# A wait for the previous group's landing at the head of each group of scatters in a fused graph and mixture-of-experts layer

## The chip, the cores and the metric

The kernel runs on one core of a Trainium2 chip. The metric is device time in microseconds (us), the median of the executions that were timed. One further execution was recorded by the profiler, and every row below comes from it.

## What is computed

The reference applies a graph layer to 128 graphs of 128 nodes and 128 features, and then a mixture-of-experts layer to the 16,384 rows that come out. Cut to what matters (`_rmsnorm`, `_gnn` and `_moe` stand for the reference's inner functions):

```python
agg = epsilon * xn + einsum('bnm,bmd->bnd', adj, xn)       # xn = layernorm(x)
h   = silu(_rmsnorm(agg @ W1 + b1, rms_weight))            # 128 -> 512
x   = x + h @ W2 + b2                                      # 512 -> 128
u   = layernorm(x)
top_v, top_i = top_k(u @ gate_w + gate_b, 2)               # 2 of 16 experts
moe = sum over the two: softmax(top_v) * (relu(u @ w1[e] + b1[e]) @ w2[e] + b2[e])
out = x + (layernorm(u + moe) * gamma + beta)
```

## The kernel before

Each engine has its instruction stream written out by hand, and the streams meet in semaphores. There are two stages.

**The front** works in 32 groups of four graphs (`GB = 4`, `NG = 32`). A step `t` of each engine holds pieces of several groups, at fixed offsets. For group g, ScalarE writes the normalised rows into the buffer `rows` (L768, in its step g+2); PE transposes them (L592), ScalarE copies the transposes out (`ut`, L795), PE makes the gate's logits (L629), VectorE picks two experts and works out the target row of each token (`slot_i`, L1101, in step g+3), and ScalarE writes the gate's tanh into the rows (L799, in step g+3). Then GpSimd sends the group's rows to the DRAM table `dispatched` with eight scatters (L493), one for each of four graphs and two experts; a scatter moves 128 rows of 132 floats. All of `rows`, `slot_i` and the semaphores `scattered` are rings of three, so ScalarE's L768 for group g waits until all eight scatters of group g-3 have landed. VectorE's L1082 adds to the adjacency blocks in each step. SP loads the coming groups in the same steps and also stores zeros into `results` (L359, 26 stores of 704 KB).

GpSimd's function `step` is the one that is changed. At the head of a group it waits for `slot_done` and `tanh_done` of that group. After four of the eight scatters (`BURST = 4`) it waits until these four have landed. It has no wait between the last four of one group and the first four of the next. "Four in a row" below means four scatters that are sent with no landing awaited between them.

**The tiles.** Rows of the same expert are taken in tiles of 256 (143 tiles). SP loads the first twelve tiles once 22 groups are scattered and a first list of tiles is made; the lists for all others need the counts of group 31. From tile 15 on (`FIRST`, `all_dispatched`) the loads wait for the landing of every scatter. Further on GpSimd gathers each token's two results with indirect DMAs (L517), and the other engines normalise and store them.

The order on PE is fixed: step 32, tile 0, step 33, tile 1, step 34, tile 2, the totals, then the tiles in order.

Of the kernel before, what the change touches and what calls it, by code (L numbers as in the profile page):

```python
# [6 lines left out]
GB = 4  # L7
# [5 lines left out]
TOPK = 2  # L13
# [7 lines left out]
RING = 3  # L21
# [25 lines left out]
def gnn_moe(nc, x, adj_t, eps, w1, b1, rms_w, w2, b2, gate_w, gate_b, w_exp, w2_exp, b2_exp, gamma, beta, out):  # L47
# [9 lines left out]
    with ctx:  # L57
# [6 lines left out]
        def ring_of(name, n):  # L64
            return [sem(f"{name}{k}") for k in range(n)]
# [174 lines left out]
        scattered = ring_of("scattered", RING)  # L240
# [46 lines left out]
        def count(i, n, per=1, each=RING):  # L287
            return per * n if i is None else i * (per * each) + per * n

        def has(i, g, n=NG):  # L290
            return i is not None or 0 <= g < n

        def pipeline(eng, step, first, lead, turns, last, each=RING):
            for t in range(first, lead):
                step(None, t)
            with eng.Fori(0, turns) as i:
                for k in range(each):
                    step(i, lead + k)
            for t in range(lead + turns * each, last):
                step(None, t)  # L300
# [7 lines left out]
        def moe_of(g):  # L308
            k = g % RINGM
            part, k = (room, k) if k < ROOM_M else (more_room, k - ROOM_M)  # L310
            n = GB * TOPK * D
            return part[:, k * n:(k + 1) * n].rearrange("p (j c d) -> p j c d", j=GB, c=TOPK)
# [139 lines left out]
        @block.gpsimd  # L452
        def _(pool):
            nc.gpsimd.memset(ident[:], 0.0).then_inc(ini, 1)
            nc.gpsimd.memset(ln_eps[:], LN_EPS).then_inc(made, 1)
            nc.gpsimd.memset(ln_eps4[:], 4 * LN_EPS).then_inc(made, 1)
            nc.gpsimd.memset(ones_f[:], 1.0).then_inc(made, 1)
            pool.wait_ge(ini, 1)
            nc.gpsimd.affine_select(out=ident[:], in_=ident[:], compare_op=ALU.not_equal, fill=1.0, base=0,
                                    pattern=[[-1, P]], channel_multiplier=1).then_inc(made, 1)  # L460
            nc.gpsimd.memset(ones_b[:], 1.0).then_inc(made, 1)

            nc.gpsimd.memset(before[:], 0.0).then_inc(ini2, 1)
            nc.gpsimd.memset(rows[:], 0.0).then_inc(ini2, 1)
            nc.gpsimd.memset(pad[:], 0.0).then_inc(ini2, 1)
            nc.gpsimd.memset(carry[:, RING - 1], 0.0).then_inc(made2, 1)
            nc.gpsimd.iota(iota_e[:], pattern=[[1, E]], base=0, channel_multiplier=0).then_inc(made2, 1)
            nc.gpsimd.iota(base_i[:], pattern=[[CAP, E]], base=0, channel_multiplier=0).then_inc(made2, 1)
            nc.gpsimd.iota(above_i[:], pattern=[[CAP, E]], base=CAP, channel_multiplier=0).then_inc(made2, 1)
            nc.gpsimd.memset(tout[:], 0.0).then_inc(made2, 1)  # L470
            nc.gpsimd.iota(iota_ti[:], pattern=[[P, 2]], base=0, channel_multiplier=1).then_inc(made2, 1)
            pool.wait_ge(ini2, 3)
            nc.gpsimd.affine_select(out=before[:], in_=before[:], compare_op=ALU.is_gt, fill=-1.0, base=0,
                                    pattern=[[1, P]], channel_multiplier=-1).then_inc(made2, 1)
            for values, full, back in ((cap_t[:], CAP_T, (1 - E) * CAP_T), (jump[:, 1], 1, 1 - E)):
                nc.gpsimd.memset(values[:, :, 0:E - 1], float(full)).then_inc(made2, 1)
                nc.gpsimd.memset(values[:, 0:NS - 1, E - 1:E], float(back)).then_inc(made2, 1)
                nc.gpsimd.memset(values[:, NS - 1:NS, E - 1:E], float(full)).then_inc(made2, 1)
            nc.gpsimd.memset(hot[:], 0.0).then_inc(made2, 1)
            pool.wait_ge(made2, N_MADE2)  # L480

            def step(i, t):
                g = t - 3
                if has(i, g):
                    k = g % RING
                    pool.wait_ge(slot_done, count(i, g + 1))
                    pool.wait_ge(tanh_done, count(i, g + 1))
                    pool.nop(nofuse=True)
                    for n in range(GB * TOPK):
                        if n and n % BURST == 0:  # L490
                            pool.wait_ge(scattered[k], count(i, g // RING, 16 * GB * TOPK, 1) + 16 * n)
                            pool.nop(nofuse=True)
                        nc.gpsimd.indirect_dma_start(  # L493
                            dispatched, bass.IndirectOffsetOnAxis(slot_i[:, k, n:n + 1], 0),
                            rows[:, k, n // TOPK, n % TOPK, :], None).then_inc(scattered[k], 16)

            pipeline(pool, step, *P1)

            pool.wait_ge(x1_done, NG)
            pool.wait_ge(need_done, 2)  # L500
            _, needs = nc.values_load_multi_w_load_instructions(
                need[0:1, :], engines=[mybir.EngineType.Pool], min_val=FIRST, max_val=NT + LAG)
            for g in range(NG):
                if g == 0 or g in SEGS:
                    pool.wait_ge(t_out, needs[len([c for c in SEGS if c <= g])])
                if g % PG == 0:
                    pool.wait_ge(place_done, g // PG + 1)
                if g >= RINGM:
                    pool.wait_ge(p_n, g - RINGM + 1)
                if 1 <= g < MIXED:  # L510
                    pool.wait_ge(moe_in[(g - 1) % RINGM], 16 * GB * TOPK * ((g - 1) // RINGM + 1))
                pool.nop(nofuse=True)  # L512
                for n in range(GB * TOPK):
                    if g < MIXED and n and n % BURST == 0:
                        pool.wait_ge(moe_in[g % RINGM], 16 * (GB * TOPK * (g // RINGM) + n))
                        pool.nop(nofuse=True)
                    nc.gpsimd.indirect_dma_start(  # L517
                        moe_of(g)[:, n // TOPK, n % TOPK, :], None, results,
                        bass.IndirectOffsetOnAxis(place[:, g, n:n + 1], 0)).then_inc(moe_in[g % RINGM], 16)
# [854 lines left out]
```

## Time and profile before

| | |
|---|---|
| median of 3 runs | 972.8 us (972.49 to 979.54) |
| the profiled execution | 971.85 us, of which the profile's span is 970.0 us |
| mean granted TensorE clock | 0.904 |
| busy in the span | PE 775.7, VectorE 602.7, ScalarE 551.6, GpSimd 508.6 us |
| GpSimd's 256 scatters (L493) | first at 69.98 us, last at 464.92 us |

Times in the rows count from the start of the span. The profile's span and the execution's time differ by 1.85 us that lie around the span.

### The profile page before, as it was taken

The page shows a single profiled execution, that of the slowest core. Times are in us where ns is not written, and L with a number is a line of the kernel's source. Part 1 is how long each engine was busy: PE and PEld are TensorE (multiplying, and loading weights), DVE is VectorE, ACT ScalarE, POOL GpSimd, SP SyncE. Part 2 cuts the span into 40 slices and gives each one's busy share as a digit, 9 for nine tenths or more (in the row PEclk, how much of TensorE's full clock was granted, in tenths as well). Part 3 has the DMA queues.
Part 4 walks back from the last instruction along what each step waited for, and adds up shares of the span by engine and source line. Part 5 has one row for each costly group of instructions (what it writes and reads, how often), then busy time and mean ns, then how long its engine had stood idle before and what let it go on. Part 6 is the DMA issues. An engine that isn't in the chain of part 4 may idle for free. (4 is left out here: it accounts for less than half of the span.)

```text
span 970.0 us, 16629 instructions
## 1 busy us (share of the span) xinstructions
PE 775.7 (80%) x3649; PEld 511.0 (53%) x3650; DVE 602.7 (62%) x2164; ACT 551.6 (57%) x1123; POOL 508.6 (52%) x539
## 2 busy tenths in 40 slices
PE   5999999999999899848789999999886976864000
PEld 3455555555555455426567777777664665643000
DVE  2678888888888767745556666767654443534233
ACT  2799999999999969862223334454432333323121
POOL 2005666666666656666103545544445554467774
PEclk9999999999999989977889999999988888877555
DMA  5354444444444311143656667787765555654222
GB/s 158 119 199 146 146 149 147 147 147 147 147 146 146 128 44 45 45 112 99 179 144 172 182 182 199 202 219 209 221 170 143 167 160 165 165 147 121 72 81 78
DMA packets 136661, 140.59 MB, mean 145 GB/s; under 512 B 18323, under 2 KB 112291, under 8 KB 136358
## 3 DMA queue, kind: packets, MB, share of 16 engines
q1 hardware_dynamic: 117750, 102.67, 35.3%
q0 software_dynamic: 16384, 34.11, 12.3%
q10 hardware_dynamic: 2480, 3.34, 1.0%
q14 instruction: 37, 0.30, 0.1%
q8 instruction: 10, 0.16, 0.1%
HBM read 74.57 MB, written 65.49 MB: 144 GB/s over the span
## 5 line engine op out<-in xcount | busy, mean ns | idle before, releaser
L493 POOL DMA_INDIRECT dispatched<-rows,slot_i x256 | 251.0, 981 | 207.5 <-issue 134.7
L517 POOL DMA_INDIRECT work<-results,place x184 | 180.4, 981 | 192.8 <-DMA work<-results,place 66.9
L824 ACT ACTIVATE hid<-bank,wts 128x256 f32<-128x256 f32 x286 | 120.0, 471 | 283.0 <-PE bank L664 283.0
L664 PE MATMUL bank<-tut,wts 128*128 128x256 f32 x572 | 164.7, 414 | 48.7 <-DVE tut L1220 43.2
L679 PE MATMUL bank<-w_all,hid 128*128 x1144 | 176.7, 301 | 0.0
L1242 DVE SCALAR_TENSOR_TENSOR tout<-bank,gate,tin 128x128 f32<-128x128 f32 x274 | 83.6, 346 | 126.6 <-PE bank L679 123.2
L679 PEld LDWEIGHTS bank<-w_all,hid 128*128 128x128 f32 x1144 | 148.4, 203 | 18.6 <-issue 3.1
L664 PEld LDWEIGHTS bank<-tut,wts 128*128 128x128 f32 x572 | 107.0, 208 | 63.1 <-DVE tut L1220 46.7
L543 PE MATMUL bank<-agg,w_sb 128*128 128x512 f32 x256 | 125.0, 611 | 0.0
L558 PE MATMUL bank<-work,w_sb 128*128 128x512 f32 x256 | 118.3, 605 | 3.8 <-ACT work L809 3.8
L517 POOL DMA_INDIRECT rows<-results,place x72 | 70.3, 977 | 51.2 <-issue 27.0
L1116 DVE SCALAR_TENSOR_TENSOR work<-bank,b_sb,rms_b 128x512 f32<-128x512 f32 x128 | 87.7, 742 | 10.0 <-PE bank L543 9.2
L809 ACT ACTIVATE work<-work,rms_sb 128x512 f32<-128x512 f32 x128 | 84.6, 710 | 0.4
L558 PEld LDWEIGHTS bank<-work,w_sb 128*128 128x128 f32 x256 | 48.1, 193 | 69.4 <-issue 54.6
L768 ACT ACTIVATE rows<-xs,nb,rs 128x256 f32 (+1 forms) x128 | 66.3, 589 | 26.3 <-DMA dispatched<-rows,slot_i 19.3
L543 PEld LDWEIGHTS bank<-agg,w_sb 128*128 128x128 f32 x256 | 47.1, 194 | 47.7 <-issue 47.7
L653 PE MATMUL bank<-ident,tin 128*128 128x128 f32 x286 | 59.1, 291 | 13.9 <-DMA tin<-dispatched 12.8
L1220 DVE COPY tut<-bank 128x256 f32<-128x256 f32 x143 | 59.3, 415 | 14.6 <-PE bank L653 14.1
L1293 DVE TENSOR_TENSOR work<-work 128x512 f32<-128x512 f32 x23 | 15.9, 692 | 74.2 <-DMA work<-results,place 74.2
L785 ACT ACTIVATE xn<-xs,nb,rs 128x128 f32 (+1 forms) x128 | 52.4, 483 | 4.7 <-DVE nb L1016 4.7
L1005 DVE BATCH_NORM_STATS2 bn<-xs 128x6 f32 (+1 forms) x128 | 48.5, 421 | 9.1 <-DMA xs<-in_x 5.7
L609 PE MATMUL bank<-adj_sb,xn 128*128 128x128 f32 x256 | 37.7, 293 | 11.8 <-issue 8.6
(190 smaller groups left out, 1032.8 us busy)
## 6 DMA issues: line engine op xcount, KB each, us to landing
tin<-dispatched SPq DMA_DIRECT2D x143, 132.0 KB, 2.8
wts<-in_w_exp SPq DMA_DIRECT2D x143, 129.0 KB
results<-tout SPq DMA_DIRECT2D x26, 704.0 KB, 3.1
results<-tout SPq DMA_DIRECT2D x137, 128.0 KB, 2.0
xs<-in_x SPq DMA_DIRECT2D x32, 256.0 KB, 2.8
adj_sb<-in_adj_t SPq DMA_DIRECT2D x32, 256.0 KB, 3.1
out<-agg SPq DMA_DIRECT2D x32, 256.0 KB, 2.4
dispatched<-rows,slot_i POOLq DMA_INDIRECT x256
```

What stands on the lines that cost most here:

```text
L493: nc.gpsimd.indirect_dma_start(dispatched, bass.IndirectOffsetOnAxis(slot_i[:, k, n:n + 1], 0), rows[:, k, n // TOPK, n % TOPK, :], None). ...
L517: nc.gpsimd.indirect_dma_start(moe_of(g)[:, n // TOPK, n % TOPK, :], None, results, bass.IndirectOffsetOnAxis(place[:, g, n:n + 1], 0)).th ...
L543: nc.tensor.matmul(h_ps[c][:, :], w1_sb[:, c * P:(c + 1) * P], agg[:, t % RING], start=True, stop=True).then_inc(h_done, 1)
L558: last = nc.tensor.matmul(out_ps[:, :], w2_sb[:, c, :], work[:, g % RING, c, :], start=(c == 0), stop=(c == HC - 1))
L664: last = nc.tensor.matmul(hid_ps[n % 2][:, c * TILE:(c + 1) * TILE], wts[:, k, c * P:(c + 1) * P], tut[:, n % 2, :], start=True, stop=True)
L679: last = nc.tensor.matmul(exp_ps[n % 2][:, a * D:(a + 1) * D], hid[:, n % 2, c, a * P:(a + 1) * P], w2_all[:, c, bass.ds(e, D)], start=Fal ...
L768: last = nc.scalar.activation(rows[:, k, j, :, 0:D], xs[:, bass.ds(count(i, g, GB) + j, 1), :].broadcast_to([P, TOPK, D]), ACT.Identity, b ...
L809: nc.scalar.activation(z, z, ACT.Silu, scale=rms_sb[:, c:c + 1]).then_inc(s_done, 1)
L824: last = nc.scalar.activation(hid[:, n % 2, c, :], hid_ps[n % 2][:, c * TILE:(c + 1) * TILE], ACT.Relu, bias=wts[:, k, F + c:F + c + 1], s ...
L1116: nc.vector.scalar_tensor_tensor(out=work[:, k, c, :], in0=h_ps[c][:, :], scalar=b1_sb[:, c:c + 1], in1=rms_b[:, k], op0=ALU.add, op1=ALU. ...
L1220: nc.vector.tensor_copy(tut[:, n % 2, :], tut_ps[n % 2][:, 0:TILE]).then_inc(t_ut, 1)
L1242: last = nc.vector.scalar_tensor_tensor(out=into[:, k, a, :], in0=exp_ps[n % 2][:, a * D:(a + 1) * D], scalar=gate[:, n % 2, a:a + 1], in1 ...
```

## The change

GpSimd's step gets one more wait in front of a group's first scatter, for groups 1 to 31: the full count of the ring semaphore of the group before.

```diff
@@ step(i, t) of GpSimd
                     pool.wait_ge(slot_done, count(i, g + 1))
                     pool.wait_ge(tanh_done, count(i, g + 1))
+                    if g >= 1:
+                        pool.wait_ge(scattered[(g - 1) % RING], count(i, (g - 1) // RING + 1, 16 * GB * TOPK, 1))
                     pool.nop(nofuse=True)
                     for n in range(GB * TOPK):
                         if n and n % BURST == 0:
```

Nothing else is altered: no other engine, no other queue, no buffer.

## Rows read from the trace of the kernel before

**Rows 1.** The page's 40 equal slices of the span: GpSimd's busy tenths, the granted clock
```profile
POOL 2005666666666656666103545544445554467774
PEclk9999999999999989977889999999988888877555
```

**Rows 2.** The page's costliest groups: line, engine, operation, count | busy, mean ns | idle before
```profile
L493 POOL DMA_INDIRECT dispatched<-rows,slot_i x256 | 251.0, 981 | 207.5 <-issue 134.7
```

**Rows 3.** Line 493 alone: duration min/median/max; idle until (us, times)
```profile
L493 POOL DMA_INDIRECT dispatched<-rows,slot_i x256: 953/959/1467, 70.0 to 464.9; - x128
...
  DMA dispatched<-rows,slot_i: 72.1, 32
```

**Rows 4.** GpSimd's timeline, 152 to 336 us: start, duration, instruction [idle before <-releaser]
```profile
152.73 0.95 POOL L493 DMA_INDIRECT dispatched<-rows,slot_i  x1 [2.10 <-DMA dispatched<-rows,slot_i]
...
250.16 0.95 POOL L493 DMA_INDIRECT dispatched<-rows,slot_i  x1 [2.08 <-DMA dispatched<-rows,slot_i]
...
255.21 1.42 POOL L493 DMA_INDIRECT dispatched<-rows,slot_i  x1 [0.30 <-issue]
...
267.58 1.16 POOL L493 DMA_INDIRECT dispatched<-rows,slot_i  x1 [0.30 <-issue]
...
335.65 0.96 POOL L493 DMA_INDIRECT dispatched<-rows,slot_i  x1 [2.11 <-DMA dispatched<-rows,slot_i]
```

**Rows 5.** Timeline of VectorE and ScalarE: one turn, then two starts of L768
```profile
255.10 0.69 DVE L1082 TENSOR_TENSOR adj_sb<-adj_sb,eps_ident 128x512 f32<-128x512 f32 x1
...
256.56 2.08 ACT L768 ACTIVATE rows<-xs,nb,rs 128x256 f32 x4 [0.65 <-DMA dispatched<-rows,slot_i]
...
263.17 0.20 ACT L799 ACTIVATE rows<-rows 128x8 f32<-128x8 f32 x1
...
360.71 2.07 ACT L768 ACTIVATE rows<-xs,nb,rs 128x256 f32<-128x256 f32 x4
...
372.47 2.06 ACT L768 ACTIVATE rows<-xs,nb,rs 128x256 f32<-128x256 f32 x4
```

**Rows 6.** Timeline around GpSimd's longest pause: ScalarE, then GpSimd
```profile
329.64 2.08 ACT L768 ACTIVATE rows<-xs,nb,rs 128x256 f32<-128x256 f32 x4 [0.53 <-DMA dispatched<-rows,slot_i]
...
345.66 2.08 ACT L768 ACTIVATE rows<-xs,nb,rs 128x256 f32<-128x256 f32 x4 [4.52 <-DVE nb L1016]
...
355.85 0.20 ACT L799 ACTIVATE rows<-rows 128x8 f32<-128x8 f32 x1
...
356.81 0.96 POOL L493 DMA_INDIRECT dispatched<-rows,slot_i  x1 [4.51 <-issue]
...
363.65 0.96 POOL L493 DMA_INDIRECT dispatched<-rows,slot_i  x1 [2.08 <-DMA dispatched<-rows,slot_i]
```

**Rows 7.** Timeline of SP's queue and GpSimd in an early turn
```profile
86.76 0.34 SPq L359 DMA_DIRECT2D results<-tout  x1
...
91.15 0.96 POOL L493 DMA_INDIRECT dispatched<-rows,slot_i  x1 [3.46 <-DMA dispatched<-rows,slot_i]
```

**Rows 8.** Timeline at the end of the front: GpSimd, ScalarE, PE, SP's queue
```profile
428.81 0.96 POOL L493 DMA_INDIRECT dispatched<-rows,slot_i  x1 [0.30 <-issue]
...
431.24 2.07 ACT L768 ACTIVATE rows<-xs,nb,rs 128x256 f32<-128x256 f32 x4 [5.93 <-DMA dispatched<-rows,slot_i]
...
433.37 1.12 PE L592 MATMUL bank<-ident,rows 128*128 128x128 f32 x4 [6.09 <-ACT rows L768]
...
464.92 0.96 POOL L493 DMA_INDIRECT dispatched<-rows,slot_i  x1 [0.30 <-issue]
...
489.19 0.39 SPq L383 DMA_DIRECT2D tin<-dispatched  x1
```

**Rows 9.** PE's timeline in 404 to 421 us; windows: length, busy (x) of PE, PEld, DVE, ACT, POOL, clock, DMA, GB/s
```profile
404.39 3.70 PE L558 MATMUL bank<-work,w_sb 128*128 128x512 f32 x8 [1.10 <-ACT work L809]
...
415.04 5.40 PE L558 MATMUL bank<-work,w_sb 128*128 128x512 f32 x8 [2.71 <-ACT work L809]
...
150.00:340.00 190.00, 178.87 (x707) 98.47 (x705) 151.99 (x594) 178.98 (x329) 123.56 (x125) 1.00 0.42 144
```

## The prediction

> **What bounds the kernel now.** I read the page's slices first. GpSimd looks far from busy: five or six tenths through the whole front, while the granted clock of PE stands at its upper level [rows 1]. A share of half can still be an engine that sets the pace, if its idle time is waits of its own. So the second view is the costliest groups: L493 has 251.0 us of work and 207.5 us of idle time before its instructions [rows 2]. The third is that line alone: 72.1 us of the idle time are 32 waits for its own scatters, one for each group, 72.1 / 32 = 2.25 us on average [rows 3]. Most of the rest is the pause of 0.30 us that stands before every dispatch.
>
> The fourth view, GpSimd's timeline, shows the order of one turn [rows 4]. The wait stands before the fifth scatter of a group. Then come eight dispatches in a row: the last four of this group and, with only the usual 0.30 us between, the first four of the next (255.21 is such a head). Fifteen turns run from 152.73 to 335.65, so a turn takes 182.92 / 15 = 12.19 us. It is made of eight dispatches of 0.96, seven pauses of 0.30, one wait of 2.1, together 11.88, and about 0.3 by which the head's dispatch is longer (1.42 in the row shown). No head waits there for its data: the group that starts at 267.58, a turn after the one at 255.21, has its last input, the tanh, at 263.37 [rows 4, 5]. GpSimd is always behind.
>
> Who follows it? ScalarE's L768 waits in each turn for the landing of the group three before, 0.65 us in the turn shown [rows 5]. Where it does not wait, two starts are 372.47 - 360.71 = 11.76 us apart [rows 5]. So the front could turn in 11.76 and turns in 12.19, since GpSimd does: GpSimd paces the front, by a small margin.
>
> At the end of the front the last such wait is the longest: ScalarE stands 5.93 us at 431.24, until the scatter sent at 428.81, the last of group 28, has landed; PE waits 6.09 us for ScalarE [rows 8]. Behind that stand, in PE's fixed order, the rest of step 33, tile 1, step 34, the totals and the lists. So the landing of group 28 starts the serial part before the tiles.
>
> **The change part by part.** It adds one instruction per group, for groups 1 to 31; it removes and moves none, and no DMA is added. What is queued behind the wait on GpSimd is the group's eight scatters; who waits for these is ScalarE's L768 three groups on, and through it PE and VectorE.
>
> *The price of one wait.* The new wait ends when the fourth of four scatters has landed, and starts when its dispatch ends, as the old wait does. Ends: 2.08 us (steady turns) and 3.46 us. The first is also the price when no more than four are out: after GpSimd's pause of 4.51 us four scatters go out alone, and the wait behind them is 2.08 [rows 6]. The second comes with a zero store that SP issued at 86.76, about 1 us before the fourth dispatch ended [rows 7]. I take the mean of all 32 waits, 2.25, nearer the lower end, because steady turns are the many; it is above 2.08, because the new phase puts a zero store near the new wait in most turns. The pause of 0.30 falls away under it: 2.25 - 0.30 = 1.95 us per head.
>
> The Trainium skill ("DMA: Bandwidth & Descriptors", section "Anatomy of one DMA — SWDGE (gpsimd) path") gives about 2.0 us per DMA plus its bytes at 436 GB/s, most of it the receipt of the last write; for 128 rows of 528 B that is an estimate of 2.16 us, and the sum would be 2.5 us smaller than by my 2.25. The 2.08 us behind four lone scatters, with the dispatch counted apart, agrees.
>
> *How many count.* 28 heads stand before the landing of group 28: 28 x 1.95 = 54.6 us. The three heads after it delay only the scatters' end. That has room: the last scatter leaves at 464.92 and has landed some 2.6 us later, and tile 15, which needs it, is loaded at 489.19 [rows 8], 21.7 us of slack against 3 x 1.95 = 5.9.
>
> *What covers a part.* Of the 28 heads one pauses already: 4.51 us at 356.81, because ScalarE was late with that group's tanh at 355.85 [rows 6]. With turns of 12.19 + 1.95 = 14.14 that lateness is covered: L768 came 345.66 - 329.64 = 16.02 us after its forerunner, 1.88 more than a new turn, and the tanh ends 10.4 us after L768 starts, 12.3 after the landing that L768 waits for, while GpSimd's new wait ends over 14 after it. So 4.51 - 0.30 = 4.2 us come back.
>
> *The longer head.* The head at 255.21 took 1.42 instead of 0.96 us, while VectorE's L1082, with two operands in SBUF, ran from 255.10 to 255.79 [rows 4, 5]. All such lengthening is 251.0 - 256 x 0.959 = 5.5 us [rows 2, 3]. In the new turn GpSimd starts a group just after L768 is released, and L1082 lies ahead of that, over the last dispatch of the group before. I expect it to lengthen that one instead: 0 net, between -5.3 (gone) and +4.
>
> *The front's own work.* ScalarE, PE and VectorE get 2.4 us of idle time in a turn of 14.14 and add nothing, as long as their own turn stays under that.
>
> *Sum.* 54.6 - 4.2 = 50.4 us on the profiled execution's own 971.85 us (span 970.0): 1022.2. The median of the runs is 0.95 us above that execution, so about 1023. Lower bound: 28 x (2.08 - 0.30) - 4.2 - 5.3 = 40.3, so about 1013. Upper bound with every new wait at 3.46: 28 x 3.16 - 4.2 = 84, so 1057; with 14 of the 28 at 3.46 and the others at 2.25, 1040.
>
> **The rivals.**
>
> *Landings get shorter, and it is not slower.* Place: both waits of a turn. With two waits a turn is 8 x 0.96 + 6 x 0.30 + 2b = 9.48 + 2b. It stays at 12.19 if b is 1.36, which leaves the time at about 972; below that it is faster. For it speaks only that fewer scatters are out at a time. Against it: four alone gave 2.08, as did eight [rows 4, 6].
>
> *The delay is absorbed behind the front.* If the tiles were held by the scatters' end alone, 31 x 1.95 - 4.2 = 56.3 us would be met by the slack of 21.7: 34.6 us are left, about 1007. Against it stand the waits of 5.93 and 6.09 us at the end of the front [rows 8], which are the chain itself.
>
> *PE's clock falls in every turn.* PE now idles little and keeps its upper level, 1.00 in 150 to 340 us; the new turn gives it a pause of about 2.4 us ahead of L592. After a pause of 2.71 us the eight matmuls of L558 took 5.40 us, after one of 1.10 us 3.70 [rows 9]. One such loss, 1.7, makes the front's turn 11.76 + 1.7 = 13.46, still under 14.14, and costs nothing. Two, 3.4, make it 15.16: 28 x 1.0 = 28 us more, about 1051. Against it: a longer turn of the front's own would close the very pause that causes it.
>
> By the Trainium skill ("TensorE: Matmul & The Clock Gate", section "HAM oscillation — how this bites in real kernels") an engine that waits on a DMA in each iteration falls back to the lower clock, 1.2 instead of 2.4 GHz, in each iteration. The 5.40 us row fits that rule; the row with the shorter pause shows that not every pause is enough.
>
> **How the numbers follow.** The forecast, 1013 to 1040, has 80 in 100; absorbed 6; clock 7; landings shorter 5; the rest 2. I name 1023. The range that leaves no more than 2 in 10 outside is 1011 to 1040. About 1% is what a measurement of this kernel can tell from no change: slower by over 1% holds the forecast, the clock and the absorbed case, 0.95 with the rest; within 1% 0.03; faster 0.02, the last two from the shorter landings.
>
> **What would show it.** Right: 63 waits of L493 for its own scatters instead of 32, near 2.1 to 2.5 us each; a turn near 14.1 us; L768 waiting about 2.5 us in each turn; no long pause at group 23; the last L768 near 482 us (431.24 + 50.4); the stretch from that L768 to the end unchanged, some 540 us. Wrong: heads that wait under 1.4 us; a turn that stays near 12.2; a scatter line that ends late while tile 1 starts as early as before; or PE's clock well under 1.00 in the middle of the front with a turn above 15.

## The result, and the profile after

| | before | after |
|---|---|---|
| median | 972.65 us (10 runs) | 1035.34 us (10 runs) |
| ratio after / before | | 1.0652, 95% interval 1.062 to 1.0685 |
| profiled span | 970.0 us | 1030.7 us |
| mean granted TensorE clock | 0.904 | 0.882 |

The change makes the kernel 62.7 us slower. Forecast were 1023, in a range of 1011 to 1040. In the changed kernel the lines behind the change stand two further on: L495 is the scatter, L770 ScalarE's writing of `rows`, L801 the tanh, L594 PE's transposes.

The page's slices and its costliest groups, as in [rows 1, 2]:

```profile
POOL 2025455545454555545530255444545545457774
PEclk9999898998998998986698999999989888888555
...
L495 POOL DMA_INDIRECT dispatched<-rows,slot_i x256 | 247.2, 966 | 277.1 <-DMA dispatched<-rows,slot_i 140.6
...
L770 ACT ACTIVATE rows<-xs,nb,rs 128x256 f32 (+1 forms) x128 | 66.3, 589 | 86.4 <-DMA dispatched<-rows,slot_i 81.9
```

GpSimd has fallen from five or six tenths to four or five in the front. Idle time before its scatters has gone from 207.5 to 277.1 us, and L770 now waits 81.9 us for landings. Line 495 alone, as in [rows 3]:

```profile
L495 POOL DMA_INDIRECT dispatched<-rows,slot_i x256: 952/958/1342, 68.4 to 530.8; - x128
...
  DMA dispatched<-rows,slot_i: 140.6, 57
...
  DVE slot_i L1103: 13.5, 6
```

57 + 6 = 63 waits stand where there were 32. The six that are put down to `slot_i` lie at heads; five of them are 2.17 to 2.19 us long, as waits for a landing are, and one is 2.55, so I count them with the others. Together the 63 are 154.1 us, 2.45 each.

GpSimd's timeline over two turns, with the transfers that SP sends, ScalarE and PE (start, duration, instruction, [idle before <-releaser]):

```profile
185.41 0.96 POOL L495 DMA_INDIRECT dispatched<-rows,slot_i  x1 [2.18 <-DVE slot_i L1103]
...
186.87 0.66 PE L594 MATMUL bank<-ident,rows 128*128 128x128 f32 x4 [0.57 <-ACT rows L770]
...
189.19 0.96 POOL L495 DMA_INDIRECT dispatched<-rows,slot_i  x1 [0.30 <-issue]
189.25 0.34 SPq L345 DMA_DIRECT2D xs<-in_x  x1
...
190.33 0.34 SPq L351 DMA_DIRECT2D adj_sb<-in_adj_t  x1
...
193.09 0.96 POOL L495 DMA_INDIRECT dispatched<-rows,slot_i  x1 [2.94 <-DMA dispatched<-rows,slot_i]
...
195.61 1.34 POOL L495 DMA_INDIRECT dispatched<-rows,slot_i  x1 [0.30 <-issue]
...
197.26 0.95 POOL L495 DMA_INDIRECT dispatched<-rows,slot_i  x1 [0.30 <-issue]
...
197.45 0.35 SPq L359 DMA_DIRECT2D results<-tout  x1
...
201.05 2.07 ACT L770 ACTIVATE rows<-xs,nb,rs 128x256 f32 x4 [4.81 <-DMA dispatched<-rows,slot_i]
...
201.71 0.95 POOL L495 DMA_INDIRECT dispatched<-rows,slot_i  x1 [3.50 <-DMA dispatched<-rows,slot_i]
...
203.18 1.12 PE L594 MATMUL bank<-ident,rows 128*128 128x128 f32 x4 [3.27 <-ACT rows L770]
...
208.56 0.96 POOL L495 DMA_INDIRECT dispatched<-rows,slot_i  x1 [2.10 <-DMA dispatched<-rows,slot_i]
...
215.40 0.96 POOL L495 DMA_INDIRECT dispatched<-rows,slot_i  x1 [2.10 <-DMA dispatched<-rows,slot_i]
```

Heads stand at 185.41, 201.71 and 215.40. The second turn, 13.69 us, is the one that the arithmetic of the prediction gives with two clean waits (9.48 + 2 x 2.1). The first, 16.30, has a wait of 2.94 behind two loads that SP sent around the end of the dispatch before it (at 190.15), one of 3.50 behind a zero store sent at 197.45, 0.76 us before the last dispatch ended (198.21), and a dispatch of 1.34. Over the whole front 23 of the 63 waits have a transfer of SP sent between 2.6 us before and 0.25 us after the end of the last dispatch, and are 2.91 us on average; the other 40 are 2.18. (The bounds are fitted to these waits.) The near ones reach from 2.11 to 4.31 us, the others from 2.08 to 3.27, so a transfer nearby does not lengthen every wait.

The end of the front, as in [rows 8], and the head that paused before [rows 6]:

```profile
402.35 0.20 ACT L801 ACTIVATE rows<-rows 128x8 f32<-128x8 f32 x1
405.43 0.95 POOL L495 DMA_INDIRECT dispatched<-rows,slot_i  x1 [3.27 <-DMA dispatched<-rows,slot_i]
...
490.27 2.07 ACT L770 ACTIVATE rows<-xs,nb,rs 128x256 f32<-128x256 f32 x4 [7.08 <-DMA dispatched<-rows,slot_i]
492.40 1.12 PE L594 MATMUL bank<-ident,rows 128*128 128x128 f32 x4 [6.02 <-ACT rows L770]
...
530.79 0.96 POOL L495 DMA_INDIRECT dispatched<-rows,slot_i  x1 [0.30 <-issue]
...
549.29 0.39 SPq L383 DMA_DIRECT2D tin<-dispatched  x1
```

The last L770 is 490.27 - 431.24 = 59.0 us later. From it to the end of the span are 540.4 us, against 538.8 before. So nearly the whole loss, 59.0 of the 60.7 us between the two spans, is made in the front; 1.7 us come after it.

### The profile page after: what moved, and what is told of

Same layout as the page of the kernel before. It is cut to its first block and busy times, and to the rows that moved or that the text cites. A ratio compares the mean times of both kernels' runs of the same rounds, so it can differ in the third digit from the quotient of the medians.

```text
span 1030.7 us, 16666 instructions
## 1 busy us (share of the span) xinstructions
PE 802.8 (78%) x3649; PEld 525.7 (51%) x3650; DVE 603.3 (59%) x2164; ACT 551.7 (54%) x1123; POOL 505.0 (49%) x539
## 5 line engine op out<-in xcount | busy, mean ns | idle before, releaser
L495 POOL DMA_INDIRECT dispatched<-rows,slot_i x256 | 247.2, 966 | 277.1 <-DMA dispatched<-rows,slot_i 140.6
L545 PE MATMUL bank<-agg,w_sb 128*128 128x512 f32 x256 | 130.0, 632 | 0.0
L770 ACT ACTIVATE rows<-xs,nb,rs 128x256 f32 (+1 forms) x128 | 66.3, 589 | 86.4 <-DMA dispatched<-rows,slot_i 81.9
L560 PEld LDWEIGHTS bank<-work,w_sb 128*128 128x128 f32 x256 | 50.1, 199 | 70.2 <-issue 60.7
L594 PE MATMUL bank<-ident,rows 128*128 128x128 f32 x128 | 22.9, 307 | 38.0 <-ACT rows L770 37.8
```

The lines of the kernel that those rows point to most:

```text
L495: nc.gpsimd.indirect_dma_start(dispatched, bass.IndirectOffsetOnAxis(slot_i[:, k, n:n + 1], 0), rows[:, k, n // TOPK, n % TOPK, :], None). ...
L545: nc.tensor.matmul(h_ps[c][:, :], w1_sb[:, c * P:(c + 1) * P], agg[:, t % RING], start=True, stop=True).then_inc(h_done, 1)
L560: last = nc.tensor.matmul(out_ps[:, :], w2_sb[:, c, :], work[:, g % RING, c, :], start=(c == 0), stop=(c == HC - 1))
L770: last = nc.scalar.activation(rows[:, k, j, :, 0:D], xs[:, bass.ds(count(i, g, GB) + j, 1), :].broadcast_to([P, TOPK, D]), ACT.Identity, b ...
```

## The experiments

Times are compared with the kernel before on the same chip; expectations are quoted as they were on record before each run.

**1 and 2. The zero stores at another time of the turn.** In both kernels SP waits for a later event of its step:

```diff
-                        sp.wait_ge(rank_done, count(i, t - 2))
+                        sp.wait_ge(u_done, count(i, t - 1))
```

> The changed kernel, but SP sends each step's zero store when ScalarE has written the rows of group t-2 (u_done) instead of when PE has ranked group t-3, so some 3 us later in the turn and away from the new wait. Theory A (a wait is about 2.1 us, and longer only where a 704 KB zero store is on its way at the same time): the 28 waits at heads, 71.5 us together in the changed kernel, fall to about 28 x 2.2 = 62, and the time falls by 7 to 11 us, to 1024 to 1028. Rival B (the long waits come from the scatters themselves, or from PE's lower clock): the waits stay at 2.55 us on average and the time stays at 1035.

> The kernel before, with the same later zero store. There the one wait of a turn ends about 5.5 us after ScalarE's L768 starts, and the store, now sent about 2 us later than before, falls into the last dispatches before it. Theory A: the waits rise from 2.1 to between 2.6 and 3.4 us in the turns that have a zero store, 22 of them, and the time rises by 10 to 25 us, to 983 to 998. Rival B: no change, 972.

In the changed kernel the ratio is 1.0671 (1.0636 to 1.0706), 1036.9 us: no gain, where theory A had 1024 to 1028. But the waits moved as theory A has it. Counted in the timeline, the 28 waits at heads fell from 71.5 to 64.9 us, and those inside groups 0 to 28 rose from 67.8 to 78.4, since SP's loads, which stand behind the zero store in its queue, now meet them:

```profile
200.49 0.96 POOL L495 DMA_INDIRECT dispatched<-rows,slot_i  x1 [2.17 <-DVE slot_i L1103]
...
204.55 0.34 SPq L345 DMA_DIRECT2D xs<-in_x  x1
205.43 0.34 SPq L351 DMA_DIRECT2D adj_sb<-in_adj_t  x1
...
208.53 0.96 POOL L495 DMA_INDIRECT dispatched<-rows,slot_i  x1 [3.30 <-DMA dispatched<-rows,slot_i]
```

In the kernel before the ratio is 1.0045 (1.0015 to 1.0075): 975.8 us: a loss, but far less than the 983 to 998 expected. In the stretch up to group 28 the waits rose by 4.1 us and the dispatches fell by 3.0. Two turns show what the moment of the store does. In the first the store leaves 0.20 us after the last dispatch has ended (231.71), in the second 0.43 us before it ends (244.46):

```profile
231.91 0.35 SPq L359 DMA_DIRECT2D results<-tout  x1
233.80 0.95 POOL L493 DMA_INDIRECT dispatched<-rows,slot_i  x1 [2.09 <-DMA dispatched<-rows,slot_i]
...
244.03 0.35 SPq L359 DMA_DIRECT2D results<-tout  x1
248.14 0.96 POOL L493 DMA_INDIRECT dispatched<-rows,slot_i  x1 [3.68 <-DMA dispatched<-rows,slot_i]
```

Up to group 13 the store leaves 0.12 us before that end or later, and the waits are 2.1 to 2.2. In groups 14 to 21 it leaves 0.43 to 1.75 us before it, and the eight waits are 2.8 to 3.7. I had expected all 22 turns to be hit.

**3. The wait at groups 29 to 31 alone.**

```diff
-                    if g >= 1:
+                    if i is None and g >= 29:
```

> The new wait at the heads of groups 29 to 31 alone. Theory A (only heads up to group 28 stand before the last L768; the end of the scatters has 21.7 us of room before tile 15): 972 to 974, no change. Rival C (the end of the scatters holds the tiles): 3 x 1.95 = 5.9 us more, 978.

1.0002 (0.9979 to 1.0025), 972.7 us: no change. The end of the scatters has room, and it does not hold the tiles.

**4. One wait per turn, but at the head.** The wait between the fourth and the fifth scatter is removed from the changed kernel.

```diff
-                        if n and n % BURST == 0:
-                            pool.wait_ge(scattered[k], count(i, g // RING, 16 * GB * TOPK, 1) + 16 * n)
-                            pool.nop(nofuse=True)
```

> The new wait stays and the old one, between the fourth and the fifth scatter of a group, is taken out: again one wait in a turn and eight scatters in a row, now the eight of one group. Theory A (the price is the number of waits in a turn): a turn near 12.2 to 12.6 us and a time of 972 to 985, the upper end if the zero stores meet the wait at its new place. Rival D (the wait at a head costs more than one inside a group, since the next group's data or ScalarE hang on it): well above, 1000 or more.

0.9976 (0.9957 to 0.9996), 968.0 us, a shade below the kernel before and under the 972 to 985 expected. The place of the wait costs nothing; the number of waits in a turn does. Two heads of this kernel:

```profile
191.82 0.96 POOL L492 DMA_INDIRECT dispatched<-rows,slot_i  x1 [2.16 <-DMA dispatched<-rows,slot_i]
...
203.79 0.96 POOL L492 DMA_INDIRECT dispatched<-rows,slot_i  x1 [2.18 <-DMA dispatched<-rows,slot_i]
```

A turn is 11.97 us here. All dispatches together are 246.3 us against 251.0, so the lengthened ones are nearly gone as well.

**5. No wait for landings at all.** The same three lines are removed from the kernel before.

> The kernel before without its wait between the fourth and the fifth scatter: GpSimd waits for no landing at all in the front, only ScalarE's L768 still waits for the group three before. Theory A (each wait of a turn costs its length, as far as GpSimd sets the pace): a turn of GpSimd is 8 x 0.96 + 8 x 0.30 = 10.1 us, less than the front's own 11.76, so the front sets the pace, the 5.93 us at the last L768 go as well, and the time falls by 10 to 17 us, to 955 to 962. Rival D (scatters that are out in larger numbers land later or hold up their own dispatch): no gain, or a loss, 972 or more.

0.9924 (0.9893 to 0.9954), 965.2 us: the fastest of all, though under the gain expected. Heads now pause for their data. The one at 201.63 starts 0.77 us after its tanh (L796) has ended, at 200.86; in the kernel before, the late head at 356.81 started 0.76 us after its tanh:

```profile
189.51 0.95 POOL L490 DMA_INDIRECT dispatched<-rows,slot_i  x1 [2.23 <-issue]
...
192.03 0.96 POOL L490 DMA_INDIRECT dispatched<-rows,slot_i  x1 [0.30 <-issue]
...
192.60 0.68 DVE L1079 TENSOR_TENSOR adj_sb<-adj_sb,eps_ident 128x512 f32<-128x512 f32 x1
...
200.66 0.20 ACT L796 ACTIVATE rows<-rows 128x8 f32<-128x8 f32 x1
...
201.63 0.95 POOL L490 DMA_INDIRECT dispatched<-rows,slot_i  x1 [2.32 <-issue]
...
424.00 2.07 ACT L765 ACTIVATE rows<-xs,nb,rs 128x256 f32<-128x256 f32 x4 [2.04 <-DMA dispatched<-rows,slot_i]
```

GpSimd no longer sets the pace. The turn shown is 12.12 us, and those of groups 7 to 22 are 12.07 on average: here the front's own turn inside its loop is 12.07, not 11.76. (Experiment 4 turned in 11.97 with GpSimd's wait still in it, so 12.07 is no floor.) The pause at group 23 grew from 4.51 to 9.32 us and took back a part of the gain. The longer runs of scatters do no harm: the dispatches are 245.7 us in all.

**6. A wait after every second scatter.**

```diff
-                        if n and n % BURST == 0:
+                        if n and n % 2 == 0:
```

> The changed kernel with a wait after every second scatter instead of every fourth: four waits in a turn, and never more than two scatters in a row. Theory A: a turn is 8 x 0.96 + 4 x 0.30 + 4 x 2.1 = 17.3 us without other transfers, 5.1 more than before; 28 turns, less the 4.2 us covered, give 138 us, 1110, and up to 1130 with waits that meet transfers of SP. Rival E (landings are quicker where fewer are out): waits of 1.5 us or less, 1060 or below.

1.1861 (1.182 to 1.1902), 1152.3 us. Four waits in a turn cost even more than the 1110 to 1130 expected. Line 495 of this kernel:

```profile
  DMA dispatched<-rows,slot_i: 301.4, 125
...
  DVE slot_i L1103: 2.2, 1
```

That is 303.6 / 126 = 2.41 us for one wait behind two scatters, and no wait is under 2.07. Landings do not get shorter with fewer scatters out: rival E falls.

**7. The wait at every third head.**

```diff
-                    if g >= 1:
+                    if g % 3 == 1:
```

> The new wait at every third head alone (groups 1, 4, 7 to 28, ten heads, all of them at or before group 28). Theory A (each wait on the path costs 1.9 to 2.3 us, whatever stands around it): 19 to 23 us more, 991 to 995. Rival F (the rings of three groups take up a delay that comes once in three turns): little or nothing, 972 to 978.

1.0157 (1.0116 to 1.0197), 987.7 us, 16.6 more: nearer theory A than F, but below its 19 to 23. The ten waits are 23.2 us, 2.02 each above the usual pause, as expected. (The edit puts an eleventh at group 31, behind group 28, where experiment 3 found no price.) What is lacking is that the dispatches got shorter (247.8 against 251.0 us) and that head 23's pause of 4.51 shrank to 2.67. Of the 16.5 us between the two spans only 11.9 stand before the last L770 (443.15); the other 4.6 come after it, and what makes them was not found.

**8. The zero stores out of the way.** They leave SP's steps, and ScalarE sends all 26 at step 0 of the changed kernel:

```diff
+                if i is None and t == 0:
+                    act.wait_ge(made2, N_MADE2)
+                    for z in range(NT * TILE // P // BLANK):
+                        act.dma_start(results_by_part[:, z * BLANK:(z + 1) * BLANK, :], blank).then_inc(zeroed, 16)
```

> The changed kernel, but all 26 zero stores are sent at once from ScalarE's queue at step 0 instead of one per step from SP's. They should be through before about 200 us; after that only the loads of the coming groups are on their way beside the scatters. The start of the front may come later, so what counts is the stretch from the first scatter to the end of group 28's last dispatch (before 359.8 us, changed kernel 420.1), and the waits after 200 us. Theory A (long waits are those that meet a transfer sent by SP): after 200 us the waits at heads are near 2.2 us, the few long ones meet loads, and the stretch falls by 5 to 12 us, to 408 to 415. Rival B (long waits come from the scatters or from PE's clock): they stay long in the same share of turns, 2.55 us on average, and the stretch stays at 420.

The time is 1064.5 us, 1.0925 (1.09 to 1.095), since the first scatter starts at 97.78 instead of 68.40 us. The stretch is 416.4 us: it fell by 3.7, less than the 5 to 12 expected: the waits at heads fell by 6.3, those inside groups rose by 3.2. The waits at the heads of groups 8 to 22 fell from 2.49 to 2.19 us on average. The long waits that are left there stand inside groups, behind loads:

```profile
217.81 0.35 SPq L345 DMA_DIRECT2D xs<-in_x  x1
218.47 0.33 SPq L351 DMA_DIRECT2D adj_sb<-in_adj_t  x1
221.69 0.99 POOL L491 DMA_INDIRECT dispatched<-rows,slot_i  x1 [3.40 <-DMA dispatched<-rows,slot_i]
...
228.65 0.95 POOL L491 DMA_INDIRECT dispatched<-rows,slot_i  x1 [2.18 <-DMA dispatched<-rows,slot_i]
```

## Why the prediction was right, and where it missed

**GpSimd paces the front: right.** The wait at the head went into the turn: experiment 7 adds a third of the waits and 16.6 us, the change all of them and 62.7, experiment 6 three per turn and 181. For the change it did so in full, as the sum below shows; in experiment 7 a part was made up elsewhere. That half of GpSimd's time was idle did not help, since that idle time was its own wait and its own pauses. The turn came to 14.57 us on average over groups 7 to 22, where I had 14.14, and L770 waited 25 times, 3.3 us each, where I had some 2.5 us in each turn.

**The price of one wait: the term that was mis-sized.** I took the mean of the old waits, 2.25 us. The 28 new ones measured 2.55, 71.5 us. The same 28 heads paused for 12.8 us before, so against my 28 x 1.95 - 4.2 = 50.4 they cost 71.5 - 12.8 = 58.7, 8.3 more. I had seen that a zero store lengthens a wait and that the new phase puts it near; I did not work out how near, nor that SP's loads meet the other wait. Experiments 1, 2 and 8 show that the transfers make the long waits: moving the stores moves the long waits, and taking them away leaves the long waits that meet loads. All three missed the sizes that I had named. A wait without such a transfer beside it is 2.18 us on average, between the 2.08 of my lower bound and my 2.25.

The Trainium skill ("DMA: Bandwidth & Descriptors", section "Latency and other measured facts") says that the fixed cost of a DMA is smaller where the load on the memory is lighter. The waits of 2.18 us without a transfer of SP beside them and of 2.91 with one agree. Whether it is the memory or the DMA engines that the transfers share, no run here tells apart.

**The other terms.** They were 0 or left out, and nearly cancel. In the stretch from the first scatter to the end of group 28's last dispatch (359.8 us before, 420.1 after) the old waits cost 2.4 more, pauses inside a burst 2.8 more, and the dispatches 3.6 less. With the heads that is 60.3, as measured. Of the pauses, two of some 2.05 us stand before the second scatter of groups 14 and 27; before the change there was one of 0.92, at group 27. Nothing in the profile names what they wait for. *The longer head* was expected to lengthen a last dispatch of the group before instead. It did so markedly in two turns only (1.34 at 195.61, and 1.26 in group 14); most of the lengthening went, within the bound of 5.3 us that I had set. Nearly every lengthened dispatch had begun while VectorE's addition to the adjacency blocks ran; one that had begun before it kept its 0.96, as at 192.03 in experiment 5. In the changed kernel the addition ran mostly beside dispatches that had already begun, or beside none.

**What is covered: right.** Group 23's tanh ends at 402.55, well before the wait that ends at 405.43. Its pause of 4.51 is gone. That wait took 3.27 us with none of SP's loads or zero stores beside it. The DMA view shows one packet of 16 KB of the instruction queue q8, at 402.21, just after the last dispatch had ended (402.16), and 1.28 us long (4.0% of 16 engines' time between 402 and 404); that it held the landing up is likely, but no run tests it.

**28 heads count, three do not: right.** Experiment 3 found nothing for the three. The rest of the kernel after the last L768 was moved, not changed: 538.8 us before, 540.4 after, and 538 to 545 in all eight experiments.

**The rivals.** *Landings get shorter* fell in experiment 6, where no wait was under 2.07. *Absorbed* fell with experiment 3 and with ScalarE's wait of 7.08 us at 490.27. *PE's clock* did fall in part, and this row answers to [rows 9]:

```profile
150.00:350.00 200.00, 174.46 (x612) 95.87 (x611) 131.63 (x521) 154.10 (x284) 106.05 (x110) 0.91 0.35 118
```

The mean granted clock is 0.91 of 2.4 GHz where it was 1.00. L594 took 1.12 us after a pause of 3.27 (granted clock 0.50, 1.2 GHz) and 0.66 after one of 0.57 (1.00, 2.4 GHz). But turns with two clean waits are 13.7 us, GpSimd's own sum, so the clock's loss stayed under the cover that I had worked out for one such loss. No experiment took the clock alone.

The Trainium skill ("TensorE: Matmul & The Clock Gate", section "HAM oscillation — how this bites in real kernels") describes a loop in which the wait for a DMA is so long that the matmuls start at the lower clock in every iteration. Here that held in some turns only: behind pauses of 3.27 and 6.02 us L594 took 1.12, behind one of 3.29 (at 321.78) it took 0.66, and it did not fall behind short ones.

**A step that was wrong without harm.** I read the front's own turn as 11.76 us, from two starts behind the loop. Inside the loop it was 12.07 in experiment 5, and at most 11.97 in experiment 4; why the two differ was not found. So GpSimd's turn was the longest by some 0.1 to 0.2 us, not 0.43. For an added wait this matters little, for a removed one much: with the longer pause at group 23, it is why experiment 5 gained 5.8 us and not 10 to 17.

## What to carry to other kernels

An engine with half its time idle can set the pace; look at what its idle time waits for, and whether anything queues behind it. A wait for a DMA's landing costs the whole latency on such an engine, here about 2.1 us a time at least, less the usual pause of 0.30, however few transfers are out; count the waits per turn, not the transfers between them. It costs so only while that engine sets the pace: taking the last wait of a turn away gained 5.8 us in all. Before taking a wait's price from the old trace, lay the new turn beside the other queues' transfers: waits with one sent near their start were 0.7 us longer on average here, and moving it may only hand the cost to the next wait.

## What the runs showed of the hardware that was not expected

In experiment 2 a 704 KB store sent 0.20 us after a scatter's dispatch had ended left its landing at 2.09 us; one sent 0.43 us before that end made it 3.68. Two, four and eight scatters behind a wait gave the same clean wait, 2.07 to 2.2 us. A GpSimd dispatch of 0.96 us took 1.34 to 1.42 where it began 0.11 to 0.18 us after VectorE's addition to the adjacency blocks (0.69 us, both operands in SBUF: L1082, in the changed kernel L1084); one that had begun 0.57 us before that addition kept its 0.96 (192.03 in experiment 5).
